# Identity transposes by TensorE in four gaps of the lone front half of a language-model tower

### What does this kernel compute?

```python
logits1 = einsum('bGgd,esd->bGges', xg, phi)            # 64-token groups
disp1, comb1 = softmax(logits1, axis=2), softmax(logits1.reshape(b, G, g, 128), -1)
yn = l2norm(einsum('bGgd,bGges->bGesd', xg, disp1)) * scale * gamma2
means = yn.reshape(b, G, 8, 4, 4, d).mean(axis=4)
se2 = l2norm(einsum('bGkmd,kdf->bGkmf', means, w_slot2) ...) * scale
logits2 = einsum('bGksd,bGkemd->bGksem', yn, se2)
disp2, comb2 = softmax(logits2, axis=3), softmax(logits2 over e and m)
u = einsum('bGkemd,kedh->bGkemh', einsum('bGksd,bGksem->bGkemd', yn, disp2), w1) + b1
o = einsum('bGkemh,kehd->bGkemd', v * gelu(gate), w2) + b2      # v, gate = halves of u
out = o combined with comb2, then with comb1
```

### Which lines change?

A new step `hold` with a count n makes TensorE transpose the identity n times into the first 128 columns of `bank[7]`. It has no wait and no signal, and nothing reads what it writes. It stands in `ALONE` five times, in four gaps: 12 ahead of `turn_slots` 0, 28 after `turn_slots` 1, 6 ahead of `inner` 0, and 12 and 6 around `turn_slots` 5, which all lie ahead of `inner` 1. The other engines know no step of that name and skip it.

```diff
 ALONE = [
-    ("turn_slots", 0), ("turn_slots", 1), ("split_ws", 0), ("means", 0), ("turn_slots", 2), ("stack_ws", 0), ("turn_slots", 3), ("inner", 0), ("means", 1),
-    ("turn_slots", 4), ("var", 0), ("turn_slots", 5), ("scale", 0), ("inner", 1), ("turn_inner", 0), ("means", 2),
+    ("hold", 12), ("turn_slots", 0), ("turn_slots", 1), ("hold", 28), ("split_ws", 0), ("means", 0), ("turn_slots", 2), ("stack_ws", 0), ("turn_slots", 3), ("hold", 6), ("inner", 0), ("means", 1),
+    ("turn_slots", 4), ("hold", 12), ("var", 0), ("turn_slots", 5), ("scale", 0), ("hold", 6), ("inner", 1), ("turn_inner", 0), ("means", 2),
...
+        def hold(n):
+
+            for _ in range(n):
+                tr(bank[7][:, 0:P], ident, ident)
...
             for name, i in order:
-                if name == "turn_slots":
+                if name == "hold":
+                    hold(i)
+                elif name == "turn_slots":
                     turn_slots(f, k, i)
```

### What did one profiled run look like?

The page is one execution under the profiler, slowest core; times in us unless marked ns, Lnnn a source line. Parts: engine busy times, 40 slices in busy tenths (PEclk is TensorE's granted clock), DMA queues, the critical chain, the costliest instruction groups (busy, mean ns, idle before and its releaser), DMA issues. The chain is left out here.

```text
span 1533.2 us, 27185 instructions
## 1 busy us (share of the span) xinstructions
PE 1328.6 (87%) x9592; PEld 1094.6 (71%) x9592; DVE 911.0 (59%) x1848; ACT 723.5 (47%) x1520; POOL 476.8 (31%) x383
## 2 busy tenths in 40 slices
PE   4389999999879994789999999999999999999744
PEld 2266666666657772678888888888888888887633
DVE  7627667776775653565755656557556566472234
ACT  5366555665425552364554454645545545453100
POOL 3604334433442222134233242332332423322100
PEclk9999999999999996899999999999999999999977
DMA  2000000000002335142262542623625336326787
GB/s 39 0 1 22 22 12 22 22 22 18 16 28 112 125 122 169 42 118 83 80 188 77 145 125 75 189 82 84 187 75 156 114 82 176 95 81 211 233 278 257
DMA packets 168295, 152.72 MB, mean 100 GB/s; under 512 B 26449, under 2 KB 162738, under 8 KB 168210
## 3 DMA queue, kind: packets, MB, share of 16 engines
q1 hardware_dynamic: 163858, 145.30, 32.3%
q10 hardware_dynamic: 4352, 6.29, 1.1%
HBM read 97.03 MB, written 41.94 MB: 91 GB/s over the span
## 5 line engine op out<-in xcount | busy, mean ns | idle before, releaser
L1897 POOL TENSOR_TENSOR x_w1l<-x_w1r,x_w1h 128x1024 fp32r<-128x1024 f32 x64 | 152.7, 2385 | 246.2 <-ACT x_w1h L1772 246.2
L1843 ACT ACTIVATE x_gl<-pair,x_b1T 128x512 f32<-128x512 f32 x128 | 88.0, 688 | 235.4 <-PE pair L1518 235.2
L1696 DVE SCALAR_TENSOR_TENSOR x_av<-pair,x_b1T,x_gl 128x512 f32<-128x512 f32 x128 | 96.0, 750 | 153.9 <-ACT x_gl L1843 153.3
L1534 PE MATMUL pair<-x_w2r,x_av 128*128 128x192 f32 x1024 | 177.9, 327 | 6.9 <-DVE x_av L1696 6.3
L1534 PEld LDWEIGHTS pair<-x_w2r,x_av 128*128 128x128 f32 x1024 | 166.7, 190 | 9.6 <-DVE x_av L1696 8.0
L1514 PE MATMUL pair<-x_sAh,x_w1h 128*128 128x512 f32 x256 | 111.6, 436 | 9.7 <-POOL x_w1l L1897 7.3
L817 DVE RECIPROCAL a_rden<-a_den 96x512 f32<-96x512 f32 x32 | 107.0, 3344 | 2.7 <-ACT a_den L960 2.7
L1515 PE MATMUL pair<-x_sAl,x_w1h 128*128 128x512 f32 x256 | 101.2, 395 | 0.0
L1516 PE MATMUL pair<-x_sAh,x_w1l 128*128 128x512 f32 x256 | 101.2, 395 | 0.0
L1517 PE MATMUL pair<-x_sB,x_w1h 128*128 128x512 f32 x256 | 101.1, 395 | 0.0
L1518 PE MATMUL pair<-x_sB,x_w1l 128*128 128x512 f32 x256 | 100.7, 394 | 0.0
(11 more groups left out here) (225 smaller groups left out, 3156.2 us busy)
## 6 DMA issues: line engine op xcount, KB each, us to landing
x_w1r<-in_L_ffn_w SPq DMA_DIRECT2D x64, 256.0 KB, 3.2
x_w1r<-in_L_ffn_w SPq DMA_DIRECT2D x128, 128.0 KB, 3.1
yn_d<-a_qp SPq DMA_DIRECT2D x16, 768.0 KB, 3.3
x_w2r<-in_L_ffn_w SPq DMA_DIRECT2D x32, 384.0 KB, 3.3
x_oS<-x_os SPq DMA_DIRECT2D x128, 96.0 KB, 2.2
c_o2b<-o_d SPq DMA_DIRECT2D x16, 768.0 KB, 10.0
arena<-yn_d SPq DMA_DIRECT2D x14, 768.0 KB, 6.6
h_d<-a_h SPq DMA_DIRECT2D x16, 384.0 KB, 2.4
```

Of the source, the lines that this page charges most:

```text
L1534: ins = mm(out, av[:, (NHC * e + h) % (NHC + 2), cols], w2r[e % 2][:, h, :], start=h == 0, stop=h == NHC - 1)
L1696: v.scalar_tensor_tensor(av[:, n % (NHC + 2), :], bank[n % 2][:, :], b1T[:, c:c + 1], gl[n % 2][:, :], ALU.add, ALU.mult).then_inc(u_act, 1)
L1843: f_(gl[n % 2][:, :], bank[2 + n % 2][:, :], ACT.Gelu_apprx_tanh, bias=b1T[:, c:c + 1]).then_inc(u_gl, 1)
L1897: p.tensor_tensor(w1l[j % 2][:, :, :, :].rearrange("p a c n -> p (a c n)"), w1r[j % 2][:, :, :, :].rearrange("p a c n -> p (a c n)"), w1h[ ...
```

### How fast was the old version?

| | before |
|---|---|
| time, median of 3 runs | 1539.42 us (1534.35 to 1539.65) |
| the profiled execution: its time, its span | 1535.27 us, 1533.2 us |
| mean granted TensorE clock, share of full | 0.968 |
| TensorE matmul busy, whole span | 1328.6 us (87%) |
| VectorE, ScalarE, GpSimd busy | 59%, 47%, 31% |
| 595 to 600 us: TensorE busy, granted clock | 0.00 of 5 us, 0.50 |
| 605 to 610 us | 0.00 of 5 us, 0.50 |
| 620 to 625 us | 1.96 of 5 us, 0.84 |
| 640 to 650 us | 7.75 of 10 us, 0.96 |
| 650 to 700 us | 43.61 of 50 us, 0.97 |

### What happened to the run time?

Change in run time: -0.36%.

The changed kernel took 1532.68 us (median of 19 runs, 1528.31 to 1540.15), the kernel before, timed beside it, 1539.45 us (19 runs, 1531.89 to 1543.22). The ratio is 0.9964 with a 95% interval of 0.9949 to 0.9979: 5.5 us faster, with 3.2 to 7.9 us inside the interval (1539.45 times 0.0036, 0.0021 and 0.0051). The two medians taken by themselves are 6.8 us apart; the ratio is worked out from all the runs of both, and this document goes by it.

A forecast was written before the change was run, and what follows sets the result against it. The lone front half was taken as a chain of hand-overs between engines, with TensorE often idle and at low clock. Gains of 1.6, 0.4, 1.0 and 0.3 us sum to 3.3 us, giving 1536.2 us, range 1531.5 to 1540.5.

The forecast's parts named there:

- the holds fit into the waits: Front half: 12 holds take 3.0 us before 602.54 us, 28 at most 7.0 us before 612.01 us.
- both loads land when they did: In the lone front half both loads stay where they are, so nothing is gained before 612 us.
- the start of the first projection: First inner projection, at 614.68 us before: earlier transposes start it perhaps 0.4 us sooner.
- dense work from 598 us on raises the clock by 612 us: Ahead of the first inner projection: the clock rises, so it takes about 1.8 us instead of 3.4 us.
- an idle stretch of 2 to 4 us behind holds that speed up: Before 612 us: if the 28 holds speed up midway, idle time can lower the clock, leaving about 1 us gain.
- The first projection: First inner projection, 614.68 to 618.05 us: a raised clock takes 1.6 us off the chain.
- The second, with its transposes: Second inner projection, mostly low before: gives about 1.0 us, and its transposes 0.3 us.
- a later low stretch near 638 us: Near 638 us, where there is no hold: the low clock stays.
- The way to slower: Clock stays low: holds delay first projection 0.8 us, second 1.4 us, giving 1541.6 us; chance of slower 0.03.

### Why the prediction held for the time and not in all its steps

The forecast was 1536.2 us, within 0.5%; measured were 1532.68 us and a ratio of 0.9964 (0.9949 to 0.9979), a gain of 5.5 us where 3.3 us had been summed. The time lies in the range. In part that is luck: of the two projections, the first ran as forecast in one of two traces of the changed kernel and mostly low in the other, the gain is 1.7 times the sum, and the traces account for half of it only (below). In what follows a hold is one of the added identity transposes, and an inner projection is a run of ten products (`inner`) in the front half of expert 0.

The main cause of the gain that the traces show is the clock at which TensorE runs the stretch from the second load of the slots to the end of the second inner projection, in a chain of hand-overs on which every engine waits. From the first to the second projection took 8.36 us in both traces of the kernel before, with the first projection at the 1.2 GHz level; where it ran wholly at 2.4 GHz (three traces with holds) it took 6.79 to 6.81 us. That is 1.6 us. From the second to the third took 9.24 and 10.60 us before, and 8.17 to 8.20 us in the two traces in which the clock stayed up: 1.0 to 2.4 us. The changed kernel got a part of this: 7.82 and 6.80 us for the first of these, 9.70 and 9.40 us for the second, and its first projection started 15.51 and 15.56 us after the stage's first load was issued, against 16.14 and 16.23 us before. By the means of two traces each that is 1.1, 0.4 and 0.7 us. With 64 products of one column in place of the transposes, at the same places, the kernel took 1.0008 times the time before (0.9993 to 1.0023), and in its trace the clock stayed at 0.50 to 620 us. So it's the array work of the transposes, not their number or place in the program. The Trainium skill, in "TensorE: Matmul & The Clock Gate", section "What's actually happening", says that the throttled state is the default and that activity releases it. These traces agree: from 605 to 610 us, in the wait for the second load, the granted clock was 0.50 in the kernel before, where TensorE did nothing, and 0.87 in the changed one, where it ran the holds.

Point by point:

- That the holds fit into the waits, and that both loads land when they did, was right: the 12 in the wait for the first load took 2.79 us, the 28 in the wait for the second took 4.13 us, and the second load was still waited for, 3.51 us. So was the start of the first projection, 0.4 us sooner (614.30 in place of 614.68 us).
- That dense work from 598 us on raises the clock by 612 us, so that the first projection takes 1.8 us in place of 3.4, was the step that failed, in one of two traces. The clock was up at 612 us, but it had risen during the 28 holds, which then ended early, and it fell once more before the projection, which took 3.0 us: six of its ten products ran at the low level and the seventh across the rise. In the second trace the clock lasted through the projection, which took 2.0 us. The prediction had named this way, an idle stretch of 2 to 4 us behind holds that speed up, at 1 us of gain in place of 3.3.
- The 24 holds near the projections (6 ahead of the first, 12 and 6 ahead of the second) were taken only as something that has to fit. With them alone, and nothing in the waits for loads, the kernel took 0.9964 times the time before (0.9951 to 0.9976), all of the gain. The 40 holds in the waits for loads alone gave 0.9976 (0.9962 to 0.999), so they too bring something, and the intervals overlap. The parts don't add up: 0.0036 and 0.0024 alone, 0.0036 together. Nor did 50 holds in place of 28 in the wait for the second load, with the clock at 1.00 from 610 us on, bring more (0.997, 0.9955 to 0.9986). Whether the 6 or the 18 of the 24 matter more was not tried.
- The first projection was sized rightly (1.6 us forecast, 1.6 us where it ran high). The second, with its transposes, was put at 1.3 us from one trace in which the clock was up for its start and for the transposes behind it; a second trace of the same kernel has it low from end to end, and the stretch to the next projection longer by 1.4 us. That term was sized from the more favourable of two executions. The changed kernel did not get it in full either: its second projection lost the clock in both traces, and the stretch to the third took 9.70 and 9.40 us.
- That a later low stretch near 638 us would stay came true for the changed kernel: from 635 to 640 us its clock was 0.70 and 0.80, against 0.73 in the kernel before. It isn't fixed, though. With one-column products in place of the holds, and with the 40 holds in the waits for loads alone, the clock was 1.00 from 635 to 650 us.
- The way to slower, a clock that stays low behind the load while the holds push the projections back, did not come: with the 24 holds near the projections alone the first one started 0.4 to 0.5 us later after the first load's issue (16.64 us against 16.14 and 16.23), about half of it because the second load came later (13.75 us against 13.47 and 13.56), and the clock rose as it began.

What stays open is half of the size. From the first load's issue to the twenty-first product of `up`, the first step behind the lone front half, the traces give 80.3 and 81.3 us before, 78.9 and 77.4 us changed, and 76.8 us with the 24 holds near the projections alone. The means differ by 2.6 us for the changed kernel, and by 4.0 us with those 24 alone, against 5.5 us by the ratio of either. The lower ends of the intervals are 3.2 us for the changed kernel (2.3 us in its second comparison) and 3.7 us for the 24 alone. One or two traces a kernel can't settle whether the rest is the traces' luck or gain elsewhere; behind the stretch the time to the end was 854.3 to 857.4 us over all eight traces, with no order by kernel (854.4 and 857.3 us before, 854.3 and 857.4 us changed).

### What carries over to other kernels?

Where TensorE waits in a chain of hand-overs, filler work, whose result nobody reads, can raise its clock for the useful work behind it. Try it first directly ahead of the products on the chain and in the gap behind them: there 24 transposes brought as much as all 64. At the start of a long wait for a load the clock that it raises may be gone when the load lands; 40 transposes there brought 0.9976 where the 24 brought 0.9964, a difference within the noise. Size it in time at the high level, as it shortens itself once the clock rises. And don't price the clock from one trace: the same kernel's low stretches move, so take several traces and let many runs decide.

### What did the runs show of the hardware that was not expected?

- The place of low clock differs between executions of one program. In the kernel before the second projection took 3.0 us from first start to last end in one trace (623.04 to 626.07) and 3.5 us in the other (626.98 to 630.52); in the changed kernel the first took 3.0 and 2.0 us. The Trainium skill, in "TensorE: Matmul & The Clock Gate", section "What's actually happening", says that the window over which activity is watched is free-running and does not reset when a kernel starts. That low stretches lie elsewhere from one execution to the next agrees with it; no run here shows that it is the reason.
- A low clock in the attention stage goes with a late start of the experts stage, in code that all these kernels share. From 420 to 460 us, in the columns of the windows, one line each of the first and the second trace of the kernel before:

```profile
420.00:460.00 40.00, 31.09 (x220) 22.93 (x219) 29.35 (x76) 10.64 (x35) 17.40 (x16) 0.91 0.07 27
```

```profile
420.00:460.00 40.00, 32.88 (x197) 23.44 (x196) 27.03 (x69) 9.88 (x31) 17.34 (x16) 0.79 0.08 27
```

  In all eight traces the clock there was either 0.91, with the first load of the experts stage issued at 598.5 to 598.8 us, or 0.79, with that issue at 601.6 to 602.4 us. That is 3 to 4 us out of a spread of 11 us between the runs of one kernel, and as large as the gain that was looked for. That the clock is the cause there was not tried.
- The length of an idle time alone did not tell whether the clock falls. After 1.96 and 1.95 us ahead of the second projection it fell within that projection in both traces of the changed kernel; after 1.96 and 1.95 us at the same place it stayed up with the 24 holds near the projections alone and with 50 holds in place of 28. After 3.51 us (the changed kernel), 3.90 us (the kernel before) and 2.59 us followed by 1.11 us (the 40 holds in the waits alone) it was down within about 1 us of the idle time's end; after 2.81 us, in the second trace of the changed kernel, with 6 holds behind it, it stayed up through the next projection.
- Transposes alone raised the clock: in the changed kernel TensorE ran nothing else from 598.83 to 608.58 us, at 0.50 until 606 us and at 1.00 from 607 us on, and the 28 of them from 604.45 us on took 4.13 us, where 28 at the low level's 0.25 us would take 7.0.
- The clock can rise behind the dense work and not in it. In the first trace of the kernel before TensorE was busy from 614.68 to 619.96 us at 0.50, and the granted clock was 0.89 from 620 to 621 us and 1.00 from there to 623 us, while it did nothing. The second projection found the clock high at 623.04 us, and lost it after three of its ten products.
